# A four-layer vision tower on eight cores: later weights folded, residuals kept in PSUM, experts placed beside routers

## The chip, the cores and the metric

The kernel is one program for the 8 cores of one Trainium2 chip. The metric is the device time in microseconds (us) of the slowest core, and a smaller number is better. The engines of a core are named as in the profile: PE (TensorE), DVE (VectorE), ACT (ScalarE), POOL (GpSimd) and SP, which here only issues transfers.

## What is computed

Two independent batches go through a tokenizer and four layers. Each layer is an attention and a mixture of experts (MoE), and each adds to the residual h of 1024 tokens by 64 features, all in fp32:

```python
h = tok(x, W)                       # patches of 16 steps, stride 8, real FFT, one product
h = h + L0_attn(norm(h))            # scores (x W) x^T / 8, messages are the tokens themselves
h = h + L0_ffn(norm(h))             # 16 experts silu(x w1) * (x w2) w3, best 2 weighted
h = h + L1_attn(norm(h))            # q, k, v, relative bias on the scores, output norm
h = h + L1_ffn(norm(h))             # 8 experts gelu(x w1 + b1) w2 + b2, best 2, plus x
h = h + L2_attn(norm(h))            # 4 blocks of linear attention (8 heads) and a gelu MLP
h = h + L2_ffn(norm(h))             # 6 experts of three products, best 2, router with a hidden layer
h = h + L3_attn(norm(h))            # 8 heads of 64
h = h + L3_ffn(norm(h))             # 4 experts and a shared one
```

## The kernel before

Four cores share a batch. All four compute all 1024 tokens through the first three layers; in the last layer each takes its own 256. The tokens stand as eight tiles of 128, in two halves of four tiles. The turned tokens `xt` are one tile of 128 by 512: features of the even tiles in rows 0 to 63, of the odd tiles in rows 64 to 127.

The program is a row of stages. Each is a block of its own, at whose end all engines meet, and inside it each engine works off its own list in the order in which it is written; semaphores join the lists. No scheduler chooses anything. The stages are:

- `embed_stage`: the series comes in `PARTS` pieces by transfer, 16 tap products for each.
- `norm_stage` before every attention and MoE: DVE takes moments (L402), POOL takes the root (L418), DVE scales (L447), PE turns the tokens (L544), ACT and DVE copy them to `xt`. PE fills its waits with products of an idle tile, `keep_warm` (L232). With a `Router` the stage goes on with logits (L1023), the two best of each token on DVE in `LAST` small steps, and turning the weights (L1039) into `ct`.
- `project_stage` (L820, L825, L835) and `own_project_stage` (L902, L912): queries, keys and values, in a block between norm and attention.
- `attention_stage`: per 128 queries, scores (L622), with the bias in layer 1 (L713, from the 4 MB tile `bias_strips`, whose transfer the norm stage ahead of it issues), maximum (L723), exponentials (L689), turning (L634), values (L650).
- `swiglu_experts_stage`: for each of the 16 experts of layer 0, PE makes both products of `xt` (L1228, four instructions), spreads the expert's weights over all rows (L1252, two), and adds the down product (L1390); ACT takes the silu (L1238), DVE multiplies it by the second product (L1413) and by the spread weights (L1419).
- `pair_experts_stage` for layers 1 and 2: two experts at a time. Up product (L1282), in layer 2 a middle product (L1470), weights (L1252), DVE product (L1553), down product (L1478). The biases and the residual are products too (`biases`, L1487 and L1492), for half 0 after the first weights and for half 1 behind the last down product. ACT copies the sums (L1344), PE turns them (L1524), DVE copies them into h (L1560).
- `encoder_layers_stage`: the four blocks of layer 2, each an attention step and an MLP step. At the head of every step DVE adds PE's sums to x (L1788), POOL adds the next bias to x (L1970), and the norm follows. The keys' maximum is one DVE operation over 1024 columns (L1845); POOL divides the queries' exponentials by their sums (L1977); the MLP's down product is 32 instructions of 64 columns a block (L2100).
- `own_experts_stage` for layer 3 and the store.

The stage list around the changed places reads:

```python
norm_stage(tw, h, keep=tw.xn)
project_stage(tw, (early_part("l0_attn"), None, qt))
attention_stage(tw, "a0", groups, ...)
norm_stage(tw, h, router=Router(tw, E0, ...), norm=norm_r0)
swiglu_experts_stage(tw, h, ups, [(tw.mid, mid), (tw.late, late)], norm_l1)
norm_stage(tw, h, (...), load=(strips[:, :, :], toeplitz, tw.strips_landed), norm=norm_l1, warm=4)
```

## Time and profile before

| | |
|---|---|
| median of 3 runs | 453.44 us (451.88 to 454.42) |
| profiled execution | 446.13 us |
| its span on the slowest core (core 3) | 444.3 us |
| spans of the eight cores | 431.7 to 444.3 us |
| PE busy | 373.1 us, 84% of the span |
| of it the idle products (L232) | 77.2 us, 222 products |
| DVE busy | 226.1 us, 51% |
| ACT busy | 160.8 us, 36% |
| POOL busy | 68.2 us, 15% |
| read from memory | 14.54 MB, most of it in the first 45 us and in three later transfers |

Times are us from the start of the span of core 3. A row of the timeline gives start, duration, engine, line, operation, output and inputs, a count where several instructions in a row are one group, and in brackets how long the engine had stood idle before it and what ended that. "PEq" is the sequencer of PE. PE's share of busy time contains the idle products, so it says little about whether PE is the bound; what a stage waits for is read from the brackets.

### The profile page before, as it was taken

How to read it: one execution, taken by the hardware profiler on the slowest of the kernel's cores; microseconds unless marked ns; L12 is line 12 of the kernel's file. 1: busy time of each engine (PE TensorE's matmuls, PEld its weight loads, DVE VectorE, ACT ScalarE, POOL GpSimd, SP SyncE). 2: the span in 40 equal slices, each digit the busy share in tenths (PEclk: the TensorE clock that was granted, in tenths of full speed). 3: DMA queues.
4: the chain of work that ended last, by engine and by line, in shares of the span. 5: the costliest groups of instructions: out<-in, count | busy, mean ns of one | idle time of the engine just before them, and what ended most of it. 6: DMA issues, size and time to landing. Idle time of an engine off the chain costs nothing. (4 is left out here: it accounts for less than half of the span.)

```text
span 444.3 us, 5686 instructions; the slowest of 8 cores (431.7 to 444.3 us)
## 1 busy us (share of the span) xinstructions
PE 373.1 (84%) x2096; PEld 216.7 (49%) x2096; DVE 226.1 (51%) x623; ACT 160.8 (36%) x285; POOL 68.2 (15%) x98
## 2 busy tenths in 40 slices
PE   3778998999987499588688888888887688999987
PEld 3444564333324256353466666666663353555653
DVE  1037637666654352753464647465452356766341
ACT  1015613322221287042255453534134134664311
POOL 0010032000001100320343333434300110000120
PEclk9998999999997979999899999999869988999995
DMA  8990000900005400010000000000000000000000
GB/s 160 214 276 29 1 1 1 208 1 0 0 1 204 176 0 1 2 48 0 0 2 0 1 2 0 1 0 1 1 0 1 0 0 0 3 1 0 1 0 6
DMA packets 4326, 14.95 MB, mean 34 GB/s; under 512 B 846, under 2 KB 3278, under 8 KB 3788
## 3 DMA queue, kind: packets, MB, share of 16 engines
q1 hardware_dynamic: 4300, 14.61, 12.7%
q8 instruction: 16, 0.26, 0.2%
q14 instruction: 10, 0.08, 0.1%
HBM read 14.54 MB, written 0.07 MB: 33 GB/s over the span
## 5 line engine op out<-in xcount | busy, mean ns | idle before, releaser
L232 PE MATMUL ps<-idle 128*128 128x512 f32 x222 | 77.2, 472 | 17.8 <-PEq L592 5.3
L418 POOL TENSOR_TENSOR ln_rstd<-ln_widened,minus_half 128x4 f32<-128x4 f32 (+1 forms) x31 | 33.9, 1094 | 231.3 <-DVE ln_widened L411 231.3
L232 PEld LDWEIGHTS ps<-idle 128*128 128x128 f32 x222 | 44.7, 217 | 38.2 <-issue 16.9
L634 PEld LDWEIGHTS ps<-w_full,a_prob 128*128 128x128 f32 x256 | 29.4, 148 | 25.2 <-issue 13.8
L723 DVE TENSOR_REDUCE a_raw_max<-ps 128x1 f32<-128x1024 f32 x24 | 29.4, 1224 | 21.5 <-PE ps L622 21.3
L634 PE MATMUL ps<-w_full,a_prob 128*128 128x128 f32 x256 | 37.1, 291 | 0.5 <-DVE a_prob_t L735 0.2
L622 PE MATMUL ps<-xt,a_q 64*128 64x512 f32 x96 | 28.2, 673 | 5.1 <-ACT a_prob L689 3.8
L1228 PE MATMUL ps<-xt,early 64*128 64x512 f32 x128 | 31.8, 615 | 0.0
L1238 ACT ACTIVATE x_silus<-ps 128x1024 f32<-128x1024 f32 x16 | 16.4, 1024 | 38.1 <-PE ps L1228 38.1
L689 ACT ACTIVATE a_prob<-ps,a_nmax 128x1024 f32<-128x1024 f32 x24 | 26.9, 1121 | 7.4 <-DVE a_nmax L726 7.2
L678 ACT COPY a_prob_t<-ps 128x512 f32<-128x512 f32 x32 | 18.9, 592 | 27.1 <-PE ps L634 27.1
L1413 DVE TENSOR_TENSOR x_gt<-x_silus,ps 128x1024 f32<-128x1024 f32 x16 | 19.5, 1222 | 16.9 <-ACT x_silus L1238 16.2
L650 PE MATMUL ps<-a_prob_t,a_v 128*64 128x256 f32 x192 | 24.9, 389 | 0.2 <-ACT a_prob_t L678 0.2
L1228 PEld LDWEIGHTS ps<-xt,early 64*128 64x128 f32 x128 | 11.0, 186 | 19.3 <-issue 18.8
L1553 DVE TENSOR_TENSOR xp_hid<-xp_a,ps 128x1024 f32<-128x1024 f32 x7 | 8.5, 1221 | 22.5 <-PE ps L1252 18.6
L1419 DVE TENSOR_TENSOR x_hid<-x_gt,ps 128x1024 f32<-128x1024 f32 x16 | 19.5, 1220 | 0.5
L781 POOL TENSOR_TENSOR h<-h,a_y 128x128 f32<-128x128 f32 x12 | 5.5, 456 | 85.9 <-DVE a_y L765 85.4
L1252 PE MATMUL ps<-ct,sel 128*128 128x512 f32 x46 | 17.1, 453 | 1.8 <-PEq L480 1.8
L735 DVE COPY a_prob_t<-ps 128x512 f32<-128x512 f32 x24 | 16.4, 683 | 4.3 <-PE ps L634 4.3
L1390 PE MATMUL ps<-x_hid,w_full 128*64 128x512 f32 x64 | 17.3, 618 | 1.3 <-DVE x_hid L1419 1.3
L713 DVE CUSTOM_DVE_ANT_0 a_logits<-ps,bias_strips 128x1024 f32<-128x1024 f32 x8 | 9.8, 1223 | 13.3 <-PE ps L622 6.7
L622 PE MATMUL ps<-a_k,a_q 64*128 64x512 f32 x32 | 10.7, 758 | 6.6 <-DVE a_raw_max L713 5.5
(228 smaller groups left out, 567.9 us busy)
## 6 DMA issues: line engine op xcount, KB each, us to landing
bias_strips<-in_toeplitz SPq DMA_DIRECT2D x1, 4096.0 KB, 16.8
w_full<-in_full SPq DMA_DIRECT2D x1, 2154.5 KB, 23.3
early<-in_early SPq DMA_DIRECT2D x2, 1028.0 KB, 16.4
mid<-in_mid SPq DMA_DIRECT2D x2, 834.0 KB, 9.6
series<-in_x SPq DMA_DIRECT2D x2, 576.0 KB, 9.1
series<-in_x SPq DMA_DIRECT2D x2, 448.0 KB, 12.7
late<-in_late SPq DMA_DIRECT2D x2, 289.0 KB, 12.2
qk_rows<-in_qk SPq DMA_DIRECT2D x1, 512.0 KB, 4.4
```

Of the source, the lines that this page charges most:

```text
L232: self.nc.tensor.matmul(self.ps[:, bank, :], self.idle[:, 0:P], self.idle[:, :], start=True, stop=True)
L418: pool.tensor_tensor(self.rstd[:, t], self.widened[:, t], self.tw.minus_half[:, t], ALU.pow)\
L622: mm = nc.tensor.matmul(ps[:, S_BANK + 2 * (i % 2) + r, :], query(g, j, nt)[row], keys[row, :], start=True, stop=True)
L634: mm = nc.tensor.transpose(ps[:, T_BANK + half, k * P:(k + 1) * P], prob[:, u % 2, (4 * half + k) * P:(4 * half + k + 1) * P], tw.w("ident"))
L650: mm = nc.tensor.matmul(ps[64 * j:64 * j + 64, O_BANK + g % 2, 0:Q], value(members[j], 2 * (w % 4) + w // 4), prob_t[:, g % 2, j, w, :], s ...
L678: nc.scalar.copy(prob_t[:, g % 2, j, 4:8, nt * P:(nt + 1) * P], ps[:, T_BANK + 1, :].rearrange("p (a b) -> p a b", a=4)).then_inc(pt_secon ...
L689: nc.scalar.activation(prob[:, i % 2, :], source, ACT.Exp, bias=nmax[:, i:i + 1], scale=scale, accum_out=total[:, g, nt, j:j + 1]).then_in ...
L723: nc.vector.tensor_reduce(raw_max[:, i:i + 1], source, AX.X, ALU.max, negate=True)\
L1228: mm = nc.tensor.matmul(tw.ps[:, bank + r, :], tw.early[row, first:first + H0], tw.xt[row, :], start=True, stop=True)
L1390: mm = nc.tensor.matmul(ps[D * r:D * r + D, Y, :], tw.w("l0_w3")[:, e * D:(e + 1) * D], hid[:, e % 2, r * BANK:(r + 1) * BANK], start=(e = ...
L1413: nc.vector.tensor_tensor(gt[:, e % 2, :], silus[:, e % 2, :], tw_banks(tw, 2), ALU.mult)\
L1419: nc.vector.tensor_tensor(hid[:, e % 2, :], gt[:, e % 2, :], tw_banks(tw, 4), ALU.mult)\
```

## The change

- Series: `PARTS` is 4, and the idle products ahead of the taps are 7.
- `project_stage` and `own_project_stage` are gone. An "opening" (`QueryOpening`, `KeyOpening`, `HeadOpening`) puts the query products, and in layer 1 the key products, at the head of each attention's lists. Values are no longer made: the attention weights the normed tokens, and the value matrix is multiplied into the output matrix by a few small products behind the first scores.
- Layer 0 experts: the tokens are weighted ahead of the second product. One selector product spreads both tiles' weights over 128 by 512, DVE multiplies `xt` by it (`xs`, 128 by 512), and the second product reads `xs`; DVE's other product is then the only one over 1024 columns. The first products and silus of the first four experts lie beside the router.
- Router: a tanh replaces the exponential, the sum, the reciprocal and the product of two weights; the table of the next function is loaded at the head of the stage; idle products stand only at named steps.
- `bias_strips` has its memory from the start, and its transfer is issued in the layer 0 experts stage.
- Pair experts: all four up products of layer 1 beside the router (layer 2: two up products and a middle one). The bias is two products of 64 rows into the down sums; the residual's products come ahead of the last down product.
- Encoder: the residual is carried in PSUM. `carry` multiplies x by the identity into the banks where the next sums gather, the norm reads those banks (`take_rows`, `centre_rows`), ACT keeps a copy. POOL's bias adds are gone, biases are folded in. The key maximum is taken by halves, ACT copies the values, DVE takes half of the query division, the MLP's down product is 8 instructions of 64 rows and 256 columns and is then turned. The norm after the last step begins in the stage.
- Idle products (6) end each experts stage.

```diff
-    PARTS = 2
+    PARTS = 4
...
+            opening.products(pe)
...
+                    if i == 0:
+                        opening.wait_first(pe)
...
+    def products(self, pe):
+        self.make_queries(pe, 0)
+        for b in range(G):
+            self.make_keys(pe, b)
+        self.make_queries(pe, 1)
...
+    def wait_first(self, pe):
+        super().wait_first(pe)
+        pe.wait_ge(self.k_even.sem, self.k_even(G))
+        pe.wait_ge(self.k_odd.sem, self.k_odd(G))
+    def behind_scores(self, pe, i):
+        nc, ps = self.tw.nc, self.tw.ps
+        if i == 0:
+            for r in range(2):
+                row = slice(D * r, D * r + D)
+                nc.tensor.matmul(ps[row, self.POST, 0:D], self.value_turned[row], self.out_weights[row], start=True, stop=True)
+            nc.tensor.matmul(ps[0:D, self.SHIFT, 0:1], self.value_weights[0:D], self.affine[1][0:D], start=True, stop=True)\
+                .then_inc(self.folded.sem, 1)
+        if i == 3:
...
-        self.LAST = 16 if second_softmax else 13
+        self.LAST = 14 if second_softmax else 11
...
+            act.wait_ge(self.step.sem, self.after(at, b))
+            nc.scalar.activation(self.e2[:, half(b)], source[:, half(b)], ACT.Tanh, scale=0.5).then_inc(self.ex.sem, 1)
+        self.ups.beside_turn(act)
...
+            for k, sign in enumerate((-0.5, 0.5)):
+                ins = nc.vector.tensor_scalar(wt[:, half(b), k], self.e2[:, half(b)], sign, 0.5, ALU.mult, ALU.add)
...
+        self.tw, self.ahead, self.buffers = tw, 4, 6
...
+            def spread_over_rows(e):
+                if e >= 1:
+                    pe.wait_ge(scaled.sem, scaled(e))
+                nc.tensor.matmul(ps[:, SPREAD, :], tw.sel128[:, 2 * e:2 * e + 2, :].rearrange("p r d -> p (r d)"), tw.ct[:, :],
+                                 start=True, stop=True).then_inc(spread.sem, 1)
+            spread_over_rows(0)
+            ups.products(pe, ups.ahead)
+            spread_over_rows(1)
+            ups.weighted_products(pe, 0)
             for e in range(E0):
+                if e + 2 < E0:
+                    spread_over_rows(e + 2)
+                if ups.ahead < e + ups.ahead < E0:
+                    ups.products(pe, e + ups.ahead)
                 if e + 1 < E0:
-                    ups.products(pe, e + 1)
-                    pe.wait_ge(hid_ready.sem, hid_ready(e + 1))
-                    spread_weights(tw, tw.sel128[:, e + 1, :], spread)
+                    ups.weighted_products(pe, e + 1)
...
+                nc.vector.tensor_tensor(xs[:, e % 2, :], tw.xt[:, :], ps[:, SPREAD, :], ALU.mult).then_inc(scaled.sem, 1)
...
-                nc.vector.tensor_tensor(gt[:, e % 2, :], silus[:, e % 2, :], tw_banks(tw, 2), ALU.mult)\
-                    .then_inc(gated.sem, 1)
-                dve.wait_ge(gated.sem, gated(e + 1))
-                dve.wait_ge(spread.sem, spread(e + 1))
...
-                nc.vector.tensor_tensor(hid[:, e % 2, :], gt[:, e % 2, :], tw_banks(tw, 4), ALU.mult)\
+                nc.vector.tensor_tensor(hid[:, e % 2, :], silus[:, e % ups.buffers, :], tw_banks(tw, ups.second_bank(e)),
+                                        ALU.mult)\
...
+            sp.dma_start(strips[0][:, :, :], strips[1]).then_inc(tw.strips_landed, 16)
...
-            norm_stage(tw, h, (tw.w("l1_ln")[:, 0:1], tw.w("l1_ln")[:, 1:2]), load=(strips[:, :, :], toeplitz, tw.strips_landed),
-                       norm=norm_l1, warm=4)
+            norm_stage(tw, h, (tw.w("l1_ln")[:, 0:1], tw.w("l1_ln")[:, 1:2]), norm=norm_l1)
...
+        self.ahead, self.ahead2 = (2, 1) if second else (pairs, 0)
...
-            def biases(b):
-                kept = [h] if extra is None else [h, extra]
-                for n, rows in enumerate(kept):
-                    nc.tensor.matmul(ps[:, FINAL[b], 0:TPG * D], tw.w("ident"),
-                                     rows[:, TPG * b:TPG * b + TPG, :].rearrange("p t d -> p (t d)"),
-                                     start=(n == 0), stop=False)
-                for t in range(TPG):
-                    c = (TPG * b + t) * P
-                    nc.tensor.matmul(ps[:, FINAL[b], t * D:(t + 1) * D], tw.ct[:, c:c + P].bitcast(F32), b3,
-                                     start=False, stop=False)
...
+            def kept(b):
+                if extra is not None and b == 0:
+                    pe.wait_ge(h_kept.sem, h_kept(1))
+                if b == 1:
+                    pe.wait_ge(ups.act1.sem, ups.act1(U))
+                nc.tensor.matmul(ps[:, FINAL[b], 0:TPG * D], tw.w("ident"),
+                                 h[:, TPG * b:TPG * b + TPG, :].rearrange("p t d -> p (t d)"), start=True, stop=False)
+            spread_pair(0)
+            if two:
+                ups.middle(pe, 1)
+                ups.products(pe, 2)
+                spread_pair(1)
+                biases()
+                downs(0)
+                ups.middle(pe, 2)
+                downs(1)
+                spread_pair(2)
+                kept(0)
+                kept(1)
+                downs(2)
...
+                spread_pair(1)
+                biases()
+                downs(0)
+                spread_pair(2)
+                kept(0)
+                downs(1)
+                spread_pair(3)
+                kept(1)
+                downs(2)
+                downs(3)
...
+            if extra is not None:
+                nc.vector.tensor_tensor(h[:, :, :], h[:, :, :], extra[:, :, :], ALU.add).then_inc(h_kept.sem, 1)
...
+            def norm_of_sums(m):
+                n, s = G * m, [sums(m - 1, b) for b in range(G)]
+                wait_sums(dve, m - 1, 0)
+                norm.take_rows(s[0], 0)
+                norm.join(dve, 0, n)
+                norm.centre_rows(dve, s[0], 0, n)
+                wait_sums(dve, m - 1, 1)
+                norm.take_rows(s[1], 1)
+                norm.join(dve, 1, n + 1)
+                norm.scale(dve, normed, 0, n)
+                norm.centre_rows(dve, s[1], 1, n + 1)
+                norm.scale(dve, normed, 1, n + 1)
...
-                    bias = tw.r(f"l2_b2{layer}" if which else f"l2_bo{layer}")
-                    pool.tensor_tensor(x[:, tiles(b), :], x[:, tiles(b), :], rows_over(bias, TPG), ALU.add)\
-                        .then_inc(bias_added.sem, 1)
...
+            def carry(m, b):
+                if m:
+                    pe.wait_ge(x_kept.sem, x_kept(G * (m - 1) + b + 1))
+                else:
+                    pe.wait_ge(x_made.sem, x_made(b + 1))
+                kept = [x] if m < 2 * LAYERS - 1 else [x, h]
+                for n, rows in enumerate(kept):
+                    if m % 2:
+                        nc.tensor.matmul(ps[:, OUT + b, LOW], tw.w("ident"), rows[:, tiles(b), :].rearrange("p t d -> p (t d)"),
+                                         start=(n == 0), stop=False)
+                        continue
+                    for par in range(2):
+                        nc.tensor.matmul(ps[:, QV + 2 * b + par, 0:KP * D], tw.w("ident"),
+                                         by_pair(rows[:, tiles(b), :])[:, :, par], start=True, stop=False)
             for layer in range(LAYERS):
                 r = G * layer
...
+                def down(b, c):
+                    pe.wait_ge(gelu_made.sem, gelu_made(2 * (r + b) + (2 if b == 0 else c + 1)))
+                    for par in range(2):
+                        mm = nc.tensor.matmul(ps[row(par), YT + b, LOW], w2[:, c * D:(c + 1) * D], hid[:, b, c, par, :],
+                                              start=(c == 0), stop=(c == 1))
+                    if c == 1:
+                        mm.then_inc(yt_made.sem, 1)
+                def turn_sums(b):
+                    kept = yt_second if b else yt_first
+                    pe.wait_ge(kept.sem, kept(layer + 1))
+                    for k in range(KP):
+                        mm = nc.tensor.matmul(ps[:, OUT + b, k * P:(k + 1) * P], yt[:, b, k * P:(k + 1) * P], tw.w("ident"),
+                                              start=False, stop=(k == KP - 1))
+                    mm.then_inc(out_made.sem, 1)
```

PE at the opening of the attention of layer 1, before. L544 turns the tokens, L820 and L825 make queries and keys, L835 the values, L622 the scores, L634 turns the probabilities; a branch is the end or the beginning of a block.

```order
L544 MATMUL ps<-w_full,xn 128x128 x4
L480 UNCONDITIONAL_BRANCH
L814 UNCONDITIONAL_BRANCH
L820 MATMUL ps<-xt,mid 128x256 x2
L825 MATMUL ps<-xt,mid 64x256 x2
L820 MATMUL ps<-xt,mid 128x256 x2
L825 MATMUL ps<-xt,mid 64x256 x2
L835 MATMUL ps<-mid,xt 128x64 x8
L811 UNCONDITIONAL_BRANCH
L609 UNCONDITIONAL_BRANCH
L622 MATMUL ps<-a_k,a_q 128x512 x6
L634 MATMUL ps<-w_full,a_prob 128x128 x8
```

The same place after the change:

```order
L569 MATMUL ps<-w_full,xn 128x128 x4
L503 UNCONDITIONAL_BRANCH
L633 UNCONDITIONAL_BRANCH
L857 MATMUL ps<-xt,mid 128x256 x2
L949 MATMUL ps<-xt,mid 64x256 x4
L857 MATMUL ps<-xt,mid 128x256 x2
L649 MATMUL ps<-a_k,a_q 128x512 x2
L988 MATMUL ps<-mid 64x64 x2
L989 MATMUL ps<-w_full,mid 64x1
L649 MATMUL ps<-a_k,a_q 128x512 x4
L664 MATMUL ps<-w_full,a_prob 128x128 x8
```

One block end and the eight value products are gone; three small weight products stand behind the first scores.

PE at the end of the pair experts of layer 1, before. L1252 spreads weights, L1478 is the down product, L1487 and L1492 add residual and biases, L1524 turns the sums.

```order
L1252 MATMUL ps<-ct,sel_1 128x512 x2
L1478 MATMUL ps<-xp_hid,w_full 64x512 x2
L1487 MATMUL ps<-h,w_full 128x256
L1487 MATMUL ps<-xn,w_full 128x256
L1492 MATMUL ps<-w_full,ct 128x64 x4
L1524 MATMUL ps<-w_full,xp_yt 128x128 x4
```

The whole stage after the change (L1776 spreads weights, L1783 is the bias, L1791 the down product, L1801 the residual, L1833 the turning):

```order
L1776 MATMUL ps<-ct,sel_1 128x512 x4
L1783 MATMUL ps<-ct,w_full 64x512 x2
L1791 MATMUL ps<-xp_hid,w_full 64x512 x2
L1776 MATMUL ps<-ct,sel_1 128x512 x2
L1801 MATMUL ps<-h,w_full 128x256
L1791 MATMUL ps<-xp_hid,w_full 64x512 x2
L1776 MATMUL ps<-ct,sel_1 128x512 x2
L1801 MATMUL ps<-h,w_full 128x256
L1791 MATMUL ps<-xp_hid,w_full 64x512 x4
L1833 MATMUL ps<-w_full,xp_yt 128x128 x4
L236 MATMUL ps<-idle 128x512 x6
```

Nothing stands any more between the last down product and the turning, and the up products have left the stage.

PE in the MLP step of an encoder block, before. L1992 turns the tokens, L2077 is the up product, L2100 the down product, L232 idle products.

```order
L232 MATMUL ps<-idle 128x512 x9
L1992 MATMUL ps<-w_full,en_normed 128x128 x2
L232 MATMUL ps<-idle 128x512
L2077 MATMUL ps<-xt,mid 128x256 x4
L1992 MATMUL ps<-w_full,en_normed 128x128 x2
L232 MATMUL ps<-idle 128x512
L2077 MATMUL ps<-xt,mid 128x256 x4
L2100 MATMUL ps<-w_full,en_hid 128x64 x16
```

The same step after the change (L2352 carries x, L2338 turns the tokens, L2460 is the up product, L2468 the down product, L2478 turns its sums):

```order
L236 MATMUL ps<-idle 128x512 x3
L2352 MATMUL ps<-x,w_full 128x256
L236 MATMUL ps<-idle 128x512 x2
L2338 MATMUL ps<-w_full,en_normed 128x128 x2
L236 MATMUL ps<-idle 128x512
L2338 MATMUL ps<-w_full,en_normed 128x128 x2
L2460 MATMUL ps<-xt,mid 128x256 x8
L2468 MATMUL ps<-en_hid,w_full 64x256 x8
L2478 MATMUL ps<-w_full,en_yt 128x128 x2
L2352 MATMUL ps<-x,w_full 128x256
L2478 MATMUL ps<-w_full,en_yt 128x128 x2
```

Both halves are turned ahead of the up products now, the down product has half as many instructions, and four turnings and two carries have come in.

## Rows read from the trace of the kernel before

**Rows 1.** Cores: span and mean granted TensorE clock.
```profile
core 3: 444.3 us, clock 0.942
```
**Rows 2.** Window over router 2: length, PE busy, granted clock, DMA share, GB/s.
```profile
316.50:332.20 15.70, 14.34 (x56) 0.67 0.00 1
```
**Rows 3.** Timeline of the embedding, and the page's DMA issues (KB, us to landing).
```profile
18.97 3.22 PEld L317 LDWEIGHTS ps<-series,taps 128*64 128x64 f32 x32 [0.57 <-DMA series<-in_x]
22.69 0.62 ACT L287 COPY embed_t<-ps 128x256 f32<-128x256 f32 x1 [3.18 <-PE ps L317]
...
series<-in_x SPq DMA_DIRECT2D x2, 448.0 KB, 12.7
```
**Rows 4.** Timeline at the opening of the attention of layer 0.
```profile
28.68 0.42 DVE L512 COPY xt<-ps 128x256 f32<-128x256 f32 x1 [0.53 <-PE ps L544]
...
32.45 1.99 PE L622 MATMUL ps<-xt,a_q 64*128 64x512 f32 x8 [0.30 <-PEq L811]
```
**Rows 5.** Timeline: router 0, one of its DVE steps, and one period of its experts.
```profile
71.70 0.24 DVE L1171 TENSOR_TENSOR rt_weight<-rt_e,rt_weight 128x4 f32<-128x4 f32 x2
...
85.02 0.73 PE L1252 MATMUL ps<-ct,sel 128*128 128x512 f32 x2
...
85.68 1.08 PE L1390 MATMUL ps<-x_hid,w_full 128*64 128x512 f32 x4
...
86.69 1.99 PE L1228 MATMUL ps<-xt,early 64*128 64x512 f32 x8
...
88.60 0.73 PE L1252 MATMUL ps<-ct,sel 128*128 128x512 f32 x2
```
**Rows 6.** Timeline from the norm of layer 1 to its first scores with bias.
```profile
136.00 4.74 PE L232 MATMUL ps<-idle 128*128 128x512 f32 x12 [2.32 <-PEq L1360]
...
138.00 0.43 DVE L447 TENSOR_TENSOR xn<-ln_xc,ln_rstd 128x256 f32<-128x256 f32 x1 [0.64 <-POOL ln_rstd L418]
...
140.58 0.60 PE L544 MATMUL ps<-w_full,xn 128*128 128x128 f32 x4
...
146.74 1.99 PE L622 MATMUL ps<-a_k,a_q 64*128 64x512 f32 x8 [1.12 <-PEq L811]
...
152.94 1.22 DVE L713 CUSTOM_DVE_ANT_0 a_logits<-ps,bias_strips 128x1024 f32<-128x1024 f32 x1 [6.53 <-DMA bias_strips<-in_toeplitz]
```
**Rows 7.** Timeline: pair experts of layer 1, first and fourth DVE product, and h.
```profile
200.27 1.22 DVE L1553 TENSOR_TENSOR xp_hid<-xp_a,ps 128x1024 f32<-128x1024 f32 x1 [1.44 <-PE ps L1252]
...
211.01 1.22 DVE L1553 TENSOR_TENSOR xp_hid<-xp_a,ps 128x1024 f32<-128x1024 f32 x1 [1.93 <-PE ps L1252]
...
215.80 0.42 DVE L1560 COPY h<-ps 128x256 f32<-128x256 f32 x1 [3.57 <-PE ps L1524]
```
**Rows 8.** Timeline: head of the second encoder block, its key maximum, the next two heads.
```profile
241.68 0.42 DVE L1788 TENSOR_TENSOR x<-x,ps 128x256 f32<-128x256 f32 x1 [3.15 <-PE ps L2100]
...
248.81 1.22 DVE L1845 TENSOR_REDUCE en_km<-ps 128x1 f32<-128x1024 f32 x1 [0.78 <-PE ps L2003]
...
256.10 0.42 DVE L1788 TENSOR_TENSOR x<-x,ps 128x256 f32<-128x256 f32 x1 [1.01 <-PE ps L2066]
...
265.56 0.42 DVE L1788 TENSOR_TENSOR x<-x,ps 128x256 f32<-128x256 f32 x1 [3.15 <-PE ps L2100]
```
**Rows 9.** The tile ln_rstd: count, ns min/median/max, first and last start.
```profile
L447 DVE TENSOR_TENSOR en_normed<-ln_xc,ln_rstd x16: 407/439/786, 219.5 to 308.1; 128x256 f32<-128x256 f32 x16
```
**Rows 10.** Timeline: pair experts of layer 2.
```profile
341.94 1.22 DVE L1553 TENSOR_TENSOR xp_hid<-xp_a,ps 128x1024 f32<-128x1024 f32 x1 [5.36 <-PE ps L1252]
...
352.26 0.42 DVE L1560 COPY h<-ps 128x256 f32<-128x256 f32 x1 [3.14 <-PE ps L1524]
```
**Rows 11.** Timeline at the opening of the attention of layer 3.
```profile
359.26 0.43 DVE L512 COPY xt<-ps 128x256 f32<-128x256 f32 x1 [1.87 <-PE ps L544]
...
366.55 1.99 PE L622 MATMUL ps<-xt,a_q 64*128 64x512 f32 x8 [1.06 <-PEq L893]
```
**Rows 12.** Timeline: four score products of layer 1 at the lower clock level.
```profile
158.14 2.08 PE L622 MATMUL ps<-a_k,a_q 64*128 64x512 f32 x4
```

1096 lines of the change are left out of this document (637 added, 459 removed).

## The prediction, made blind

> **What bounds the kernel now.** I read the cores first. The profiled execution took 446.1 us and core 3, whose span of 444.3 us sets it, had a mean granted clock of 0.942 [rows 1]. In the rows the clock stands at one of two levels, 2.4 and 1.2 GHz, so the lower one held for 2 x (1 - 0.942) x 444.3 = about 52 us. Router 2 is one such place: its window shows 0.67 [rows 2].
>
> Then I went through the timeline stage by stage, because PE's 84% hides two different things. In the attentions and in the experts of layer 0, PE's own products fill the time. Everywhere else PE waits for a chain through DVE, ACT and POOL, or for a block to begin, and idle products fill the wait. A saving counts there only if it shortens the chain. So each term below is read between two points that the chain must pass. The durations come from this one execution; the median of the shown runs stands 453.4 - 446.1 = 7.3 us above it, and I add that at the end.
>
> **The series.** The last transferred piece is half the series. Its taps begin at 18.97, when the transfer has landed, and end at 22.69, so 3.7 us of taps follow the last byte [rows 3]. With four pieces a quarter follows, 1.85 us. The bytes are the same and the queues work them off at the same rate; if smaller transfers cost more, the gain goes, and 0 is the other bound. **1.9.**
>
> **Opening of attention 0.** Tokens ready at 28.68 + 0.42 = 29.10, first scores at 32.45: 3.35 us, with a block's end and six idle products in it [rows 4]. What must remain is four products of 256 columns (a quarter of the time of the eight of 512, 0.5), a copy of 0.42 and three hand-overs, some 1.6 in all. **1.7**, bounds 1 and 2.5.
>
> **Router 0 and its experts.** A period of the experts is 88.60 - 85.02 = 3.58 us, and PE has no gap in it: weights 0.66 (85.02 to 85.68), down product 1.01 (to 86.69), both products 1.91 [rows 5]. Two thirds of the weights' time stay for one selector product, 0.45; the period becomes 0.45 + 1.01 + 1.91 = 3.37. DVE has 1.22 and a half-width product of about 0.7 in it, 1.9 in sum, and stays behind PE. Sixteen periods give 3.4. Four first products (0.95 each) go beside the router in place of one expert's two: 1.9 more, for PE ran idle products there. One last wait for DVE costs back some 0.1. The router loses two steps of 0.24 and half of its turning and copying; I take 1.6, bounds 0.5 and 2. Together **6.8**, bounds 4 and 8.
>
> **Norm of layer 1.** The second half is normed at 138.43, but PE turns it only at 140.58, behind twelve idle products that took 4.74 us at the lower clock [rows 6]. Nine stand there now; the six in the stage before end while DVE adds. **1.5**, bounds 0 and 2.15.
>
> **Opening of attention 1.** The first scores with bias begin on DVE at 152.94 and wait for the transfer of the bias tile; the first four of the eight score products, half of 1.99, are done at 147.8 [rows 6]. The tile is now asked for a whole experts stage earlier, so 5.1 us go. Next is the opening itself: turned at 141.18, scores at 146.74, 5.56 us. Queries, keys and queries (1.5 us of products, copies mostly beside them), the copy to `xt` and the hand-overs need 3.4. The products that fold the weights stand between the first scores and the next; I charge 0.5. 5.1 + 2.1 - 0.5 = **6.7**, bounds 5 and 8.
>
> **Pair experts of layer 1.** The four DVE products begin from 200.27 to 211.01, one per 3.58 us, though each takes 1.22 [rows 7]. PE between two of them then holds only weights 0.66 and a down product 1.01, and at two of them a residual product or the bias: 1.85 on average, so 3 x 1.85 = 5.6 for 10.7, which is 5.1 saved. Behind the last down product, residual and bias products stood ahead of the turning; they give 1.6. DVE's residual add is ahead of everything and hides under the first weights. **6.7**, bounds 4 and 7.5.
>
> **Encoder.** The attention step lasts 256.10 - 241.68 = 14.42 us and the MLP step 265.56 - 256.10 = 9.46 [rows 8]. From an attention step go: x's add (0.42, here and in the MLP step), half of the key maximum of 1.22, the values' copy from DVE's list, and half of POOL's division. The scaling of the norm takes 439 ns in the median and up to 786 [rows 9]; the long ones lie under POOL's bias add, and 0.35 of each goes. I sum 2.1 for the attention step. The MLP step gains the same 0.8 at its head and gives some back: up products now wait for both halves, and the sums are copied and turned. I take 0.45. Four blocks: 10.2, and 0.3 from the norm that begins inside the stage. **10.5.** Bounds 7, if copying x on ACT and carrying it delay each step by 0.4, and 13.
>
> **Router 2 and the pair experts of layer 2.** h is there at 352.26, 20.0 us after the end of the router's window at 332.2 [rows 2]; DVE's middle product waited 5.36 us [rows 10]. PE's work left in the stage: three weights 2.0, three down products 3.0, two middle products 3.9, one up product 1.1, bias and residual 1.0; 11 us, and 1.1 to h. That is **8.0** less, with 0.3 of it in the router, bounds 5.5 and 9.
>
> **Norm and opening of layer 3.** The norm, with the same idle products at the lower clock, gives 0.8. From tokens ready at 359.69 to scores at 366.55 are 6.86 us [rows 11], of which query products, a copy and hand-overs keep 2.5; 0.4 go to folding. **4.8** together, bounds 3 and 5.5. Router 3 and its experts: two steps shorter, but ACT's up activations now stand ahead of the exponential; 0.
>
> The sum is 1.9 + 1.7 + 6.8 + 1.5 + 6.7 + 6.7 + 10.5 + 8.0 + 4.8 = 48.6 us. 446.1 - 48.6 = 397.5 on this execution; with the 7.3 it is **404.8 us**.
>
> **Rivals.** First, DVE and POOL hold each other up: the query division is now on both at once, each with two inputs in SBUF. The trace has the sign of it in rows 9: 786 beside 439 ns. The same excess of 0.35 a block makes 1.4 us, so 406.2. The Trainium skill states such a rule (SBUF — State Buffer, "SBUF: two separate sides"): of a DVE operation with two SBUF inputs and a GpSimd operation that reads SBUF, the one that begins first holds a shared port pair and the other waits. By that rule, the bias adds that go are a gain as I counted it.
>
> Second, the chain of the experts is not hidden: weights 0.45, tokens 0.7, second product 0.95, DVE 1.22 and down product 1.01 in a row are 4.3 a period. For it speaks that only two `xs` and two `hid` are there; against it, that weights are spread two experts ahead. 16 x 0.93 = 15 more: 420.
>
> Third, the clock: with other stretches of dense and idle work, lower stretches fall elsewhere. Four score products take 2.08 us at the lower level [rows 12], and 1.0 at the upper [rows 6]. 22 us more at it, on PE's path, cost 11: 416.
>
> Fourth, on the other side: the experts of layer 0 run at the lower level throughout, because PE has no gap there and the router ahead is fuller too. 16 x 3.37 = 54 us more: 459, slower than before. It decides from the point where the lower level holds 97 us more of PE-bound running than today, 49 of them lost. Against it: that stage is as dense now and mostly granted 2.4 GHz, as its 1.99 for eight products shows [rows 5].
>
> Fifth, the change does little: the bias tile still lands late, since three transfers queue ahead of it, and carried residuals cost what they save. 12 to 15 us of the sum remain: 440.
>
> **Chances.** Forecast 0.56, ports 0.14, chain 0.12, clock 0.12, lower level in the experts 0.03, little 0.03. Within 0.5%, which is about what a measurement of this kernel can tell from no change, ends only a mix of the last two: 0.01. Faster 0.96, slower 0.03. Of the unknown costs, the encoder's bounds (-2.5 to +3.5) and the others' weigh most; added in squares they give 6 either way. The range of 395 to 418 takes in these and the clock's case, and leaves the chain's, the last two and a better clock outside.
>
> **What would show it.** A period of 3.37 in the experts of layer 0, PE without a gap. The first DVE product with bias 1.2 us after its scores. Heads of encoder blocks 21.3 us apart. Pair experts with DVE products 1.9 apart, and turning right behind the last down product. Wrong would be: DVE waiting for weights in the experts; PE waiting for ACT's copy of x ahead of a carry; DVE operations of twice their length beside POOL; or a mean clock well under 0.94.

## The result, and the profile after

The change takes 406.08 us (median of 5 runs, 394.68 to 414.03), the kernel before 453.44 (median of 5, 450.60 to 455.46). The forecast was 404.8, with 395 to 418. The profiled execution took 394.68 us against 446.13. The runs of the change lie so far apart because in three of the five a pair of cores is slowed (in a later trace such pairs show a granted clock of 0.81, which is neither of the two levels, from 14 to 174 us); the rows, stretches and mean spans below leave such cores out, and so does the ratio to the kernel before of 0.874, with a 95% interval of 0.862 to 0.887.

The cores of the change (span, mean granted clock), to be read against [rows 1]: the slowest, and the others nearly as long.

```profile
core 3: 389.0 us, clock 0.974
...
core 6: 392.8 us, clock 0.965
```

I cut the span at the first statistics inside each norm's own block (L402 before, L416 in the change). From attention 0 on these are the second half's, because the stage ahead takes the first half's. The columns "before" and "now" are the slowest core of the profiled execution, core 3 before and core 6 now; each sums to its span. The column "mean less" is the same difference between the means of all eight cores.

| Stretch | before | now | less | mean less | forecast |
|---|---|---|---|---|---|
| start to norm of layer 0 | 24.78 | 20.93 | 3.9 | 3.8 | 1.9 |
| norm and attention 0 | 39.66 | 37.91 | 1.8 | 1.4 | 1.7 |
| router 0 and its experts | 71.56 | 64.68 | 6.9 | 6.8 | 6.8 |
| norm and attention 1 | 51.72 | 39.98 | 11.7 | 9.6 | 8.2 |
| router 1 and pair experts | 30.79 | 24.53 | 6.3 | 6.2 | 6.7 |
| encoder, router 2, pair experts | 136.46 | 125.70 | 10.8 | 13.6 | 18.5 |
| norm and attention 3 | 69.21 | 61.82 | 7.4 | 6.6 | 4.8 |
| router 3 to the end | 20.15 | 17.27 | 2.9 | 0.2 | 0 |
| sum | 444.3 | 392.8 | 51.5 | 48.2 | 48.6 |

Now the rows. First the embedding (timeline, core 6): the taps of the last piece begin 1.9 us earlier than in [rows 3], and the copy behind them follows after 2.0 us in place of 3.7. The opening of attention 0 has 1.64 us between tokens (24.82 + 0.42) and scores, against 3.35 in [rows 4].

```profile
17.05 1.20 PE L322 MATMUL ps<-series,taps 128*64 128x128 f32 x18 [0.56 <-DMA series<-in_x]
...
19.07 0.39 ACT L292 COPY embed_t<-ps 128x128 f32<-128x128 f32 x1 [2.14 <-PE ps L322]
...
24.82 0.42 DVE L535 COPY xt<-ps 128x256 f32<-128x256 f32 x1 [0.53 <-PE ps L569]
...
26.88 1.99 PE L649 MATMUL ps<-xt,a_q 64*128 64x512 f32 x8 [0.18 <-DVE a_q L873]
```

A period of the experts of layer 0, from first product to first product: 78.10 - 74.75 = 3.35 us, against 3.58 in [rows 5]. PE goes from one row to the next without a gap, and one selector product (0.49) stands where there were two.

```profile
74.75 1.13 PE L1442 MATMUL ps<-xt,early 64*128 64x512 f32 x4
75.71 1.02 PE L1442 MATMUL ps<-x_xs,early 64*128 64x512 f32 x4
76.67 1.08 PE L1688 MATMUL ps<-x_hid,w_full 128*64 128x512 f32 x4
77.68 0.49 PE L1672 MATMUL ps<-ct,sel 128*128 128x512 f32 x1
78.10 1.13 PE L1442 MATMUL ps<-xt,early 64*128 64x512 f32 x4
```

From the norm of layer 1 to the first scores with bias. Against [rows 6], the idle products take 2.31 us for nine (upper clock) and not 4.74 for twelve; the second half is normed at 125.95 and turned at once; and DVE's first bias product waits 0.77 us for PE, where it waited 6.53 for the transfer. The 4 MB of the tile land 20.6 us after their issue, now under the experts.

```profile
123.52 2.31 PE L236 MATMUL ps<-idle 128*128 128x512 f32 x9 [1.10 <-PEq L1646]
...
125.52 0.43 DVE L470 TENSOR_TENSOR xn<-ln_xc,ln_rstd 128x256 f32<-128x256 f32 x1 [0.64 <-POOL ln_rstd L432]
125.67 0.38 PE L569 MATMUL ps<-w_full,xn 128*128 128x128 f32 x2
...
129.83 1.13 PE L649 MATMUL ps<-a_k,a_q 64*128 64x512 f32 x4
...
130.99 1.22 DVE L748 CUSTOM_DVE_ANT_0 a_logits<-ps,bias_strips 128x1024 f32<-128x1024 f32 x1 [0.77 <-PE ps L649]
```

The four DVE products of layer 1's pair experts, with h behind them: 5.25 us from the first to the last start (176.49, in a row of two, to 181.74), against 10.74 in [rows 7].

```profile
176.49 2.35 DVE L1856 TENSOR_TENSOR xp_hid<-xp_a,ps 128x1024 f32<-128x1024 f32 x2
...
179.63 1.22 DVE L1856 TENSOR_TENSOR xp_hid<-xp_a,ps 128x1024 f32<-128x1024 f32 x1 [0.80 <-PE ps L1776]
...
181.74 1.22 DVE L1856 TENSOR_TENSOR xp_hid<-xp_a,ps 128x1024 f32<-128x1024 f32 x1 [0.88 <-PE ps L1776]
...
185.31 0.42 DVE L1864 COPY h<-ps 128x256 f32<-128x256 f32 x1 [2.35 <-PE ps L1833]
```

The heads of encoder blocks on core 3 of the same execution, which answer to [rows 8] (241.68 and 265.56, 23.88 apart): 21.37.

```profile
209.20 0.50 DVE L416 BATCH_NORM_STATS2 ln_moments<-ps 128x6 f32<-128x128 f32 x2 [1.01 <-PE ps L2478]
...
230.57 0.50 DVE L416 BATCH_NORM_STATS2 ln_moments<-ps 128x6 f32<-128x128 f32 x2 [1.01 <-PE ps L2478]
```

On core 6 two of the blocks take 24.7 and 24.8 us in place of 21.4. The windows (length, then busy time and count of PE, PEld, DVE, ACT and POOL, granted clock, DMA share, GB/s) show why: the same work, DVE and ACT as busy as in a short block, and a clock of 0.79; each has one stretch of some 10 us at the lower level.

```profile
209.70:234.40 24.70, 22.33 (x144) 16.27 (x143) 12.67 (x43) 12.78 (x28) 4.73 (x6) 0.79 0.00 1
234.40:259.20 24.80, 22.29 (x144) 16.40 (x143) 12.67 (x43) 12.77 (x28) 4.73 (x6) 0.79 0.00 1
259.20:280.80 21.60, 18.85 (x145) 13.40 (x144) 12.59 (x42) 12.44 (x27) 4.74 (x6) 1.00 0.00 1
```

The tile `ln_rstd` (count, ns min/median/max, first and last start) against [rows 9]: the scaling takes 425 ns and never more than 452, where 786 stood.

```profile
L470 DVE TENSOR_TENSOR en_normed<-ln_xc,ln_rstd x16: 417/425/452, 189.0 to 274.9; 128x256 f32<-128x256 f32 x16
```

The timeline of layer 2's pair experts on core 6, to be read against [rows 10]: the last of the three DVE products waits 4.26 us, and h follows at 311.02, 30.2 us after the last sums of the encoder (280.80), where it was 38.9.

```profile
298.52 1.22 DVE L1856 TENSOR_TENSOR xp_hid<-xp_a,ps 128x1024 f32<-128x1024 f32 x1 [1.43 <-PE ps L1776]
301.96 1.22 DVE L1856 TENSOR_TENSOR xp_hid<-xp_a,ps 128x1024 f32<-128x1024 f32 x1 [2.22 <-PE ps L1776]
307.44 1.22 DVE L1856 TENSOR_TENSOR xp_hid<-xp_a,ps 128x1024 f32<-128x1024 f32 x1 [4.26 <-PE ps L1776]
311.02 0.42 DVE L1864 COPY h<-ps 128x256 f32<-128x256 f32 x1 [2.35 <-PE ps L1833]
```

At the opening of attention 3 tokens are ready at 317.11 (316.69 + 0.42) and scores begin at 319.47: 2.36 us against 6.86 in [rows 11].

```profile
316.69 0.42 DVE L535 COPY xt<-ps 128x256 f32<-128x256 f32 x1 [0.53 <-PE ps L569]
...
319.47 1.13 PE L649 MATMUL ps<-xt,a_q 64*128 64x512 f32 x4
```

My theory at this point: the waits went as forecast, and what the sum misses is the clock, which rises where idle products now fill the ends of stages and falls in the encoder. The rival: the sum misses work and waits that I mis-sized, and the clock only follows. So the mechanisms stand in the trace, but several stretches miss their terms: on the mean of eight cores the start, layer 1's attention and layer 3's norm and attention give 1.4 to 1.9 us more, and the encoder with what follows gives 4.9 less. The experiments take the parts apart; in all but two of them the kernel is the change, run again or with one edit (the two say so), and a stretch with a name of a stage is a row of the table. The change's own stretches repeat within 0.1 us from execution to execution where the clock does the same: attention 1 took 39.98 on both cores read above and 39.98 in another run.

### The profile page after: what moved, and what is told of

The parts are those of the page before. It is cut to its first block and busy times, and to the rows that moved or that the text cites. A ratio compares the mean times of both kernels' runs of the same rounds, so it can differ in the third digit from the quotient of the medians.

```text
span 392.8 us, 5655 instructions; the slowest of 8 cores (384.8 to 392.8 us)
## 1 busy us (share of the span) xinstructions
PE 343.6 (87%) x2101; PEld 199.3 (51%) x2101; DVE 208.5 (53%) x602; ACT 165.1 (42%) x307; POOL 53.5 (14%) x77
## 3 DMA queue, kind: packets, MB, share of 16 engines
q1 hardware_dynamic: 4364, 14.20, 13.6%
## 5 line engine op out<-in xcount | busy, mean ns | idle before, releaser
L236 PE MATMUL ps<-idle 128*128 128x512 f32 x167 | 54.4, 454 | 12.0 <-PEq L616 5.3
L236 PEld LDWEIGHTS ps<-idle 128*128 128x128 f32 x167 | 32.4, 207 | 23.5 <-issue 13.8
L682 PE MATMUL ps<-a_prob_t,xn 128*64 128x256 f32 x256 | 32.9, 388 | 0.2 <-issue 0.2
L712 ACT COPY a_prob_t<-ps 128x512 f32<-128x512 f32 x32 | 18.9, 590 | 25.3 <-PE ps L664 25.3
L1724 DVE TENSOR_TENSOR x_hid<-x_silus,ps 128x1024 f32<-128x1024 f32 x16 | 19.5, 1221 | 16.4 <-PE ps L1442 15.1
L682 PEld LDWEIGHTS ps<-a_prob_t,xn 128*64 128x64 f32 x256 | 16.4, 136 | 9.9 <-issue 3.5
L1442 PE MATMUL ps<-xt,early 64*128 64x512 f32 x64 | 17.6, 636 | 0.5 <-ACT x_silus L1468 0.5
L1442 PE MATMUL ps<-x_xs,early 64*128 64x512 f32 x64 | 16.9, 605 | 0.0
L820 POOL TENSOR_TENSOR h<-h,a_y 128x128 f32<-128x128 f32 x12 | 5.5, 456 | 74.8 <-DVE a_y L801 74.3
L1714 DVE TENSOR_TENSOR x_xs<-xt,ps 128x512 f32<-128x512 f32 x16 | 11.0, 687 | 4.0 <-PE ps L1672 3.7
L649 PEld LDWEIGHTS ps<-xt,a_q 64*128 64x128 f32 x96 | 7.6, 188 | 10.9 <-issue 5.4
L2243 ACT ACTIVATE xt<-ps,w_full 128x256 f32<-128x256 f32 x12 | 6.8, 564 | 14.2 <-PE ps L2338 13.8
## 6 DMA issues: line engine op xcount, KB each, us to landing
bias_strips<-in_toeplitz SPq DMA_DIRECT2D x1, 4096.0 KB, 20.6
```

Of the source, the lines that this page charges most:

```text
L236: self.nc.tensor.matmul(self.ps[:, bank, :], self.idle[:, 0:P], self.idle[:, :], start=True, stop=True)
L649: mm = nc.tensor.matmul(ps[:, S_BANK + 2 * (i % 2) + r, :], query(g, j, nt)[row], keys[row, :], start=True, stop=True)
L682: mm = nc.tensor.matmul(ps[64 * j:64 * j + 64, O_BANK + g % 2, 0:Q], value(members[j], 2 * (w % 4) + w // 4), prob_t[:, g % 2, j, w, :], s ...
L712: nc.scalar.copy(prob_t[:, g % 2, j, 4:8, nt * P:(nt + 1) * P], ps[:, T_BANK + 1, :].rearrange("p (a b) -> p a b", a=4)).then_inc(pt_secon ...
L1442: mm = nc.tensor.matmul(tw.ps[:, bank + r, :], tw.early[row, first:first + H0], tokens[row, :], start=True, stop=True)
L1724: nc.vector.tensor_tensor(hid[:, e % 2, :], silus[:, e % ups.buffers, :], tw_banks(tw, ups.second_bank(e)), ALU.mult)\
```

## Experiments on the parts of the gain

**The series in two parts.**

```
-    PARTS = 4
+    PARTS = 2
```

> The change with the series in two pieces again. In the trace of the change the first norm begins at 19.8 to 20.9 us, 3.9 to 5.0 us earlier than before (24.8 on core 3); my term was 1.9, from the taps of the last piece alone. Theory A, taps alone: the last taps take 3.7 us and not 1.97, the norm begins 1.8 us later, at 21.6 to 22.7, and the last piece lands at the same time, 17.0. Theory B, smaller transfers also land earlier: the last piece lands at 18.9 as before, and the norm begins 3.7 us later, at 23.5 to 24.7.

Measured: 395.53 us; mean span of the eight cores 392.1 against 388.4. The last piece's taps begin at 17.23 (core 2) and 18.11 (core 6), against 17.05, and the copy follows after 3.72 us, as before the change. The norm begins at 23.04 and 23.93, against 19.76 and 20.93.

```profile
17.23 1.08 PE L322 MATMUL ps<-series,taps 128*64 128x256 f32 x8 [1.15 <-DMA series<-in_x]
...
20.95 0.61 ACT L292 COPY embed_t<-ps 128x256 f32<-128x256 f32 x1 [4.22 <-PE ps L322]
```

The four parts are worth 3.1 us on the mean of eight cores (norm at 23.58 against 20.46): 1.7 of taps behind the last byte (the term), 0.2 of copy, and the rest an earlier landing (the last taps begin at 17.78 against 16.60 in the mean, 18.11 against 17.05 on core 6), which I had not counted. That lies between the two theories. Some 0.6 us between this kernel's norm and that of before (24.21 in the mean) is left over; other edits at the start or another execution may be the reason.

**The bias tile asked for late**, at the norm of layer 1 as before the change.

```
-            sp.dma_start(strips[0][:, :, :], strips[1]).then_inc(tw.strips_landed, 16)
...
-            norm_stage(tw, h, (tw.w("l1_ln")[:, 0:1], tw.w("l1_ln")[:, 1:2]), norm=norm_l1)
+            norm_stage(tw, h, (tw.w("l1_ln")[:, 0:1], tw.w("l1_ln")[:, 1:2]), load=(strips[:, :, :], toeplitz, tw.strips_landed), norm=norm_l1)
```

> The change with the bias tile's transfer issued in the norm stage of layer 1 again. Theory A, the transfer is simply late: issued at about 123.5 and 16.8 us on its way as before, it lands at 140.3, while the first scores are made at 129.8; DVE's first product with bias waits 9.3 us beyond today's 131.0, and the span grows by 9.3. Theory B, the pause also lets the clock fall behind it: a stretch of 4 to 8 us at the lower level follows the wait, as at 153 to 161 us before, and the span grows by 9.3 plus 2 to 4. Theory C, the attention catches up some of it: under 7.

Measured on core 6: attention 1 takes 48.42 us against 39.98, 8.4 more. DVE waits 6.69 us for the tile:

```profile
134.10 1.22 DVE L748 CUSTOM_DVE_ANT_0 a_logits<-ps,bias_strips 128x1024 f32<-128x1024 f32 x1 [6.69 <-DMA bias_strips<-in_toeplitz]
```

PE idles with it (on core 6 for 5.86 us, to 135.38), and on all six cores that can be compared the clock is low for 7 to 10 us, beginning within that idle time; on core 6 from 131 to 142, where the window shows 0.53:

```profile
131.00:142.00 11.00, 6.62 (x22) 3.63 (x23) 5.19 (x12) 4.79 (x9) 0.31 (x1) 0.53 0.12 42
```

DVE begins 6 us later than the scores allow (they are made by 128.1), and the remaining 2.4 go with the lower clock. On the six cores attention 1 grows by 7.7 to 10.6 us, of which 1.2 to 2.4 are not the wait. So theory B has the kind of loss right and both of its sizes too high. In the kernel before the same thing stood there (a fall that begins at 147 to 154 on seven of its eight cores), and my term had priced only the wait.

**The opening's products in a block of their own**, ahead of the attention's block. What they compute stays.

```
+        with nc.Block() as ahead:
+            @ahead.tensor
+            def _(pe):
+                opening.products(pe)
...
-            opening.products(pe)
```

> The change with the query and key products and their copies of each attention in a block of its own, nothing else moved. Theory A, the block's end and beginning are a good part of what the openings gained: the first scores of each of the three attentions begin 0.9 to 1.2 us later, 3 us together. Theory B, the copies were what the scores waited for and the block costs nothing: under 0.3 each, 1 us together.

Measured: from tokens to scores 2.39 to 2.43 us against 1.64 in attention 0 (2.91 on one core at the lower clock), and from the start of DVE's last copy to `xt` to scores 4.33 against 3.35 in attention 1, 4.00 against 2.78 in attention 3: 0.8 + 1.0 + 1.2 = 3.0 us, the expected size. The whole is 397.27 us, mean span 392.1 against 388.4; part of the rest is the clock, which is low for 10 us in attention 0 on three cores. A block's end between two dependent products costs about 1 us in this kernel.

**One expert's first products ahead of the router's end in place of four.**

```
-        self.tw, self.ahead, self.buffers = tw, 4, 6
+        self.tw, self.ahead, self.buffers = tw, 1, 6
```

> The change with the first product of one expert of layer 0 beside the router, not of four. Theory A, only PE's work is moved: three pairs of products (0.95 each) come into the stage, 2.9 us, and the period of 3.35 us stays. Theory B, silu and DVE's product are hidden only because the first products are far ahead: PE waits for DVE in each period, the period becomes 3.8 or more and the stage 8 us longer.

Measured: the stretch takes 69.4 to 72.2 us on six cores (71.37 on core 6) against 64.68, in the mean 6.2 more. The period is still 3.36 (83.05 - 79.69, and again to 86.41) and PE has no gap in it. So 3 x 0.95 = 2.9 us are the products that moved into the experts. For the other 1.9 to 4.6 the windows show the cause: on core 6 PE is busy for 4.84 of 8 us beside the router, and then the clock is low for 10 of the next 11 us of expert work. The third row is the first window of core 6 in the change, where PE is busy for 7.47.

```profile
59.00:67.00 8.00, 4.84 (x33) 3.13 (x33) 6.29 (x50) 2.93 (x6) 3.64 (x4) 1.00 0.00 0
67.00:78.00 11.00, 10.14 (x23) 3.10 (x23) 4.90 (x8) 1.40 (x2) 0.00 (x0) 0.53 0.63 142
...
59.00:67.00 8.00, 7.47 (x45) 4.11 (x45) 6.29 (x50) 4.46 (x8) 3.64 (x4) 1.00 0.00 1
```

All six cores compared show this stretch, and none of the change's does. The products ahead thus pay twice: for their own time, and by keeping PE busy through the router.

**The division of the queries on GpSimd alone**, which tests the rival of the ports.

```
-                dve.wait_ge(q_inv.sem, q_inv(r + 2))
-                normed_queries(nc.vector, 1).then_inc(q_dve.sem, 1)
...
+                    pool.wait_ge(q_inv.sem, q_inv(G * (m // 2) + 2))
+                    normed_queries(pool, 1).then_inc(q_dve.sem, 1)
```

> The division of the queries by their lengths in the encoder, which the change splits between GpSimd (0.77 us of each span, L2120) and VectorE (0.49 us beside it), goes to GpSimd in both halves. Theory A (the split is worth what it saves in order, both operations on the path): the second half is ready 0.77 us after the first in place of 0.49 us, so that the scores of the second half begin some 0.3 to 0.8 us later in each of the four blocks, and the block period at the upper clock goes from 21.37 to 21.7 to 22.2 us, 1.3 to 3.2 us in all. Theory B (the two engines slow each other on their common port, so that the split gives nothing): GpSimd's operations get shorter than 0.77 us when VectorE doesn't divide beside them, and the period stays within 0.2 us of 21.37.

Measured: 395.26 us, mean span 388.6 against 388.4. The first two rows are of the change, the third of this kernel (timeline, core 3); an operation of GpSimd takes some 0.38 us in either (0.77 for two, 1.50 for four).

```profile
240.06 0.77 POOL L2120 TENSOR_TENSOR en_qn<-en_qe,en_qiv 128x128 f32<-128x128 f32 x2 [6.72 <-DVE en_qiv L2194]
...
240.68 0.50 DVE L2120 TENSOR_TENSOR en_qn<-en_qe,en_qiv 128x128 f32<-128x128 f32 x2
```

```profile
243.09 1.50 POOL L2120 TENSOR_TENSOR en_qn<-en_qe,en_qiv 128x128 f32<-128x128 f32 x4 [6.73 <-DVE en_qiv L2194]
```

The divisions begin 21.38 us apart from block to block, against 21.37. So both theories miss in part. The engines do not slow each other here, and the rows say why this is a weak test of it: VectorE begins its divisions at 240.68, when GpSimd's end at 240.83, so that the two overlap for 0.15 us. The rival's loss didn't come; what a longer overlap of the two would cost is not shown. And the split saves nothing either: the second half, which ends 0.8 us later in its order, is not what the scores wait for. It is an edit at zero in the change.

## Experiments on the clock

In the kernel before, the lower level shows on every core behind the experts, where PE waits for copies and adds (at 131 to 140 and at 212 to 222), and at router 1 (at 178 to 191). By the mean clocks of the eight cores it held for 22 to 52 us a core, 35 in the mean. In the change it holds for 8 to 27, 16 in the mean: at 25 to 35 (opening of attention 0), at 160 to 168 (router 1), in the encoder once on six cores, twice on core 6 and not at all on core 4, and for the last 1 to 4 us.

**The six idle products behind each experts' sums taken out.**

```
-            tw.keep_warm(IDLE, 6)
...
-            tw.keep_warm(IDLE, 6)
```

> The change without the six idle products at the end of each experts stage (three places). Theory A, they keep the clock: the engine then stands idle for some 3 us at each of these stage ends, the lower level comes back at the norms of layers 1, 2 and 3 (before: 4 to 8 us long each), 12 to 18 us more of it a core, and the span grows by 4 to 8 us. Theory B, the falls of before had other causes (the wait for the bias tile, other stages): no new stretches, the span within 1 us.

Measured: on cores 0 to 3, lower stretches are back behind the experts of layer 0 (between 119 and 130, three of them), in the encoder's first block (between 186 and 210, three) and behind layer 2's experts (between 307 and 319, all four), 16 to 36 us in sum. Attention 1 takes 41.3 to 43.5 us on the three cores with a fall ahead of it and 39.98 on the one without. Norm and attention 3 take 63.0 to 63.2 us against 61.82. The mean span of all cores of this kernel that can be compared is 392.2 against 389.3 of the change's. The idle products are worth some 3 us, less than the 4 to 8 expected; 1.6 and 1.2 stand in these two stages, and the rest goes with the falls in the encoder, which differ from core to core in any case.

**The same two sets put into the kernel before**, without anything else of the change.

```
+            tw.keep_warm(2, 6)
...
+            tw.keep_warm(1, 6)
```

> The kernel before with one thing of the change, six idle products at the end of each experts stage. Theory A, these products hold the clock: the lower stretches at 133 to 140, 218 to 222 and 355 to 359 us are gone, the one behind the wait for the bias tile stays, 12 us less of lower level, the span 4 to 6 us shorter. Theory B, the falls had other causes: same stretches, span within 1 us, or up to 1 us longer where idle products delay the turned tokens.

Measured: the stretches at 131 to 140 and at 212 to 222 are gone on all eight cores; those at the bias wait (146 to 159) and behind router 1 (180 to 198) stay. The median is 449.01 us (446.42 to 453.92) against 453.82 of the kernel before on that chip, but by the cores that can be compared (mean span 435.7 on six, against 436.6 on the eight of [rows 1]'s execution) it is 1 us. So the falls go with so small an edit, and the 4 to 6 us expected of it don't come. Norm and attention 3 take 67.2 us in the mean against 68.4. Attention 1 takes 50.3 against 49.6: the bias tile still lands late, so what the norm gains there is waited away.

**Idle products in three more waits of each encoder block.**

```
+                tw.keep_warm(1, 1)
                 pe.wait_ge(k_first.sem, k_first(layer + 1))
...
+                tw.keep_warm(1, 1)
                 pe.wait_ge(k_second.sem, k_second(layer + 1))
...
+                tw.keep_warm(1, 1)
                 turn_queries(0)
```

> The change with three idle products more in each attention step of the encoder, in the waits for the turned keys and the divided queries. In the change two blocks of core 6 took 24.7 and 24.8 us, the others 21.4, because PE ran at the lower level in them. Theory A, gaps in the attention step let the clock fall: all blocks take 21.4 to 21.8 us on all cores, the slowest core gains 3 to 6. Theory B, the falls come whatever PE does there: one or two blocks a core still take 24.7, and the idle products cost 0.2 to 0.5 a block.

Measured: 397.80 and 398.17 us, mean span 393.1. Every core still has a fall of 10 to 15 us in the encoder, and the blocks at the upper clock are longer, 21.81 us against 21.37: the three products stood in PE's way for 0.44 us a block.

**All idle products of the encoder taken out** (seven places).

```
-                tw.keep_warm(WARM[0], 1)
...
-                tw.keep_warm(WARM[1], 3)
```

> All idle products of the encoder's blocks are taken out (7 places of 1 to 3 products); the work stays. Theory A (they hold the upper clock in the blocks' waits): more than the one block in four shows a stretch at the lower clock, such a block taking about 24.7 us in place of 21.37, so that the encoder grows by 3 to 7 us. Theory B (they change nothing for the clock): the fall stays one per encoder on most cores, and the encoder is as long or up to 1 us shorter than in the change (92.77 us with one fall or two half ones).

Measured: the encoder's stretch takes 128.3 to 140.1 us on the eight cores, 133.3 in the mean, against 119.0 to 125.7, 121.8 in the mean, in the change. Cores 4 and 5, the shortest, show the lower level in six to eight pieces there; over the whole span it holds for 37 to 72 us on six cores. The median is 428.88 us (426.50 to 430.83, 6 runs). One block of core 4 as a window:

```profile
220.60:244.70 24.10, 18.71 (x131) 13.56 (x132) 12.66 (x43) 12.65 (x27) 4.77 (x7) 0.86 0.00 1
```

Theory A has the direction, and its 3 to 7 us are too few: the mean is 11.5 us longer. The encoder's idle products hold the upper clock in its waits, though they don't hold it everywhere.

## Experiments on what was left

**The order of layer 2's pair experts**: the third pair's up products ahead of the second's middle ones, and its middle products ahead of the biases and the first down product. ACT's list follows the first of these.

```
+                ups.products(pe, 2)
                 ups.middle(pe, 1)
-                ups.products(pe, 2)
                 spread_pair(1)
+                ups.middle(pe, 2)
                 biases()
                 downs(0)
-                ups.middle(pe, 2)
                 downs(1)
```

> In the stage of the pair experts over two layers (router 2), the up products of the third pair are issued ahead of the middle products of the second. Theory A (the 4.26 us for which VectorE's third product waits in the change stem from where its up products stand in TensorE's order): that wait falls to some 2.5 us, h of the stage is written about 1.7 us earlier (30.2 us from the last sums of the encoder to h becomes about 28.5), and the whole becomes 1 to 2 us shorter, at the limit of what can be told. Theory B (TensorE's sum of work in the stage sets its end, and the wait of VectorE is only its idle time): h comes within 0.5 us of where it was.

Measured: 395.39 us, mean span 389.4. The third DVE product still waits 4.38 us, and from the first to h it is 13.23 us in place of 12.49 (307.17 - 294.68 on core 3 of the change): 0.7 longer. Theory A is wrong. The timeline of this kernel's core 0:

```profile
290.91 1.22 DVE L1856 TENSOR_TENSOR xp_hid<-xp_a,ps 128x1024 f32<-128x1024 f32 x1 [1.43 <-PE ps L1776]
294.96 1.22 DVE L1856 TENSOR_TENSOR xp_hid<-xp_a,ps 128x1024 f32<-128x1024 f32 x1 [2.83 <-ACT xp_a L1559]
300.56 1.22 DVE L1856 TENSOR_TENSOR xp_hid<-xp_a,ps 128x1024 f32<-128x1024 f32 x1 [4.38 <-PE ps L1776]
304.14 0.42 DVE L1864 COPY h<-ps 128x256 f32<-128x256 f32 x1 [2.35 <-PE ps L1833]
```

**The last version: the third pair's weights spread ahead of the down products too, and 20 idle products behind attention 1.** The first edit goes on top of the order of the run before.

```
+                ups.products(pe, 2)
                 ups.middle(pe, 1)
-                ups.products(pe, 2)
                 spread_pair(1)
+                ups.middle(pe, 2)
                 biases()
+                spread_pair(2)
                 downs(0)
-                ups.middle(pe, 2)
                 downs(1)
-                spread_pair(2)
...
-                            lambda pool: (scale_encoder_weights(tw, pool), branch.beside(pool)), branch, norm_r1, warm=8,
+                            lambda pool: (scale_encoder_weights(tw, pool), branch.beside(pool)), branch, norm_r1, warm=20,
```

> Two edits in separate stages. In the pair experts over two layers the spreading products of the third pair stand ahead of the down products of the first two, and its up products ahead of the second's middle ones. Theory A, formed on the run before (the third DVE product waits for its spreading products, which stand last in TensorE's order): from the first DVE product (L1856) to h (L1864) 10.5 to 11.5 us in place of 12.49. Theory B (work of the stage, not its order): 12.3 us or more. And behind the attention of layer 1 TensorE gets 20 idle products in place of 8. Theory A (the wait of 4 us there lets the clock fall, as in 11 profiles): the stretch at the lower clock at 160 to 168 us is gone on every undisturbed core, and from norm r1 to norm r2's first statistics 24.3 in place of 24.5 to 25.3 us, or up to 1 us less; Theory B: it stays. In all 0 to 3 us less than the change, undisturbed executions 392 to 396 us.

Measured for the first edit: 12.95 us from first product to h. The third product now waits for a down product (L1791), which must have read the place in `xp_hid` that it writes (timeline, core 2):

```profile
298.31 1.22 DVE L1856 TENSOR_TENSOR xp_hid<-xp_a,ps 128x1024 f32<-128x1024 f32 x1 [3.58 <-PE ps L1791]
302.42 0.42 DVE L1864 COPY h<-ps 128x256 f32<-128x256 f32 x1 [2.88 <-PE ps L1833]
```

Twice the order was turned and h came later, by 0.7 and 0.5 us. The first time the wait stayed as it was, the second time it only changed what it waits for: PE has the same work to do ahead of the last product, and with two places in `xp_hid` that product stands behind the first down product too. Theory B has it so far, though the delays lie at or just beyond its half microsecond; a third place, or an order with the first down product earlier, was not tried.

For the second edit, the lower clock at 160 to 168 is gone on all six cores compared, and router 1 with its experts takes 23.10 us against 24.4 to 25.3 on the eight cores of the change (24.53 on core 6), 1.3 to 2.2 less and more than either theory asked. The first two windows are core 2 of this kernel and the third, for comparison, core 6 of the change:

```profile
156.00:162.00 6.00, 4.95 (x24) 3.79 (x22) 4.80 (x16) 0.00 (x0) 2.21 (x3) 1.00 0.01 3
162.00:168.00 6.00, 5.39 (x37) 3.67 (x37) 3.94 (x28) 2.38 (x6) 2.88 (x5) 1.00 0.28 87
```

```profile
162.00:168.00 6.00, 4.46 (x15) 3.28 (x17) 2.72 (x9) 1.86 (x3) 3.84 (x6) 0.72 0.26 90
```

Two of its cores (2 and 7) have no fall in the encoder at all, with the encoder's code unchanged; they need 119.5 us from the encoder's start to the norm of layer 3, with 0.5 of it from the first edit. In the change core 4 has no fall either and takes 119.0, against 122.3 with one (core 3) and 125.7 with two (core 6): 3.3 us each. The other four do show falls in it, three of them between 192 and 205, where the change had none. In all: 393.76 us (mean span 388.2) against 392.57 to 395.67 (388.1 to 389.8) of the change. That is the same. What router 1 gives, the other stage and the encoder's falls take back in part.

The change itself, run again:

> The change once more, as the measure for the next three on the same chip. Lower level of the clock in the trace: some 15 to 28 us a core, in the first units of the attentions 0 and 3, in router 1 and in one or two places of the encoder; none at the norms of layers 1 and 3, where all cores had it before. Nothing differs between the theories here.

It gave a median of 414.18 us (392.57 to 416.49, 5 runs) against 453.82 of the kernel before, and attention 1 took 39.98 us once more. The two medians of the change differ by 8 us, its lowest times by 2.

## Why the prediction was right, and where it was not

The time: 406.08 against 404.8. That the two lie 1.3 us apart is luck: the five executions of the change lie 19 us apart for a reason that no term of mine holds, and the two shortest, 394.68 and 395.67, lie at the lower edge of my range. The sum is the better test: 48.6 us stand against 51.5 between the two profiled spans and 48.2 between the means of their eight cores. But the misses cancel in it:

- **Series, 1.9.** 3.9 came. The four parts alone give 3.1 (first experiment): the taps behind the last byte are as worked out, but I held the landing fixed, and it comes earlier as well. The term was mis-sized; the bound that it needed was on the upper side.
- **Opening of attention 0, 1.7.** 1.8, and 1.64 us between tokens and scores against my 1.6.
- **Router 0 and experts, 6.8.** 6.9, with a period of 3.35 against 3.37. But the explanation was short of half: without the products ahead, the clock falls and costs another 1.9 to 4.6 us, which my 1.9 for them did not hold.
- **Norm and attention 1, 8.2.** 11.7 came on core 3 and core 6, 8.1 between core 6 before (48.10) and core 6 now. The waits went as forecast; what I left out is the clock. On core 3 it was low for some 11 us of this stretch before and not at all now until its end. The experiment with the late tile puts wait and clock back together, 8.4 on core 6.
- **Pair experts of layer 1, 6.7.** 6.3, of which the stretch at the lower clock at router 1 takes some 1.4 back, as the last experiment shows. The DVE products are 5.25 us apart against my 5.6.
- **Encoder, 10.5, and layer 2, 8.0.** The step that failed is the encoder's. A block at the upper clock takes 21.37, as forecast (21.3), though split differently: attention 12.9 where I had 12.3, MLP 8.5 where I had 9.0. But I took the clock of the blocks as given. Before the change none of core 3's blocks had a fall but the first; now up to two do, and one of 10 us costs 3.3 us. From its first statistics to its last sums the encoder took 94.84 us before and takes 92.77 (core 6, two falls) or 89.43 (core 3, one): 86.1 without (core 4), so 8.7 structurally against 10.5, and 2.1 as it came on core 6. The missing 1.8 are not in the period, which I had, but at the ends: the first block went from 23.2 to 21.7 us, 1.5 less in place of 2.55, the last one is 0.3 longer than the others, and the 0.3 for the norm that begins inside do not show. Layer 2's experts gave 8.7 from the last sums to h against my 8.0, at a clock of 1.00 where [rows 2] show 0.67; their third DVE product still waits.
- **Norm and opening of layer 3, 4.8.** 7.4 on core 3 to core 6, 5.8 between cores 6. The opening is 2.36 us against my 2.5; the rest is again a lower stretch at the norm that is gone.
- **Router 3 and its experts, 0.** Structurally 0: 17.1 (core 6) before and 17.27 now. The 2.9 in the table are core 3's lower clock in its last 12 us before.

Of the rivals, the ports' one did not come: no scaling of the encoder's norm takes over 452 ns, and the divisions, which overlap for 0.15 us only, are as long as expected. The 786 ns before the change, which stood at the scalings that ran beside GpSimd's bias adds, are gone with them. The Trainium skill's rule on the shared port pair ("SBUF — State Buffer", section "SBUF: two separate sides") agrees with that. The chain of the experts is hidden: DVE waits for PE or ACT, and PE waits for DVE only once, 0.37 us at the last down product. The clock, to which I gave 0.12 as a loss of 22 us at the lower level, went the other way: 8 to 27 us now against 22 to 52 before. On the mean of eight cores that is 35 us before and 16 now, so some 9 us of PE's time, which my terms price only where they stand on rows at the lower clock; the encoder loses up to 7 us inside it. So part of what the work of the encoder did not give, the clock of other stages gave, and the runs do not part the two for every stage. The gains of the pair experts and of the encoder's steps themselves are read from rows alone: no run takes them back.

The 7.3 us from the execution to the median was no property of the kernel. From the lowest time to the median the two sets of runs of the change show 11.4 and 21.6. By the profiled executions alone the forecast was 397.5 and came out at 394.7.

What stays open: why one encoder block in four falls, on another core another one and on core 4 none, though all run the same instructions in the same order. More idle products there do not remove it, and none makes it general. Whether a longer stage ahead of it moves it is not shown: cores without a fall are there with it (the last version) and without it (the change).

## What to carry to other kernels

Where a critical transfer, a block's end or a router's chain leaves TensorE idle, price the clock with the wait: here, on core 6, the bias tile's wait was 6 us and the clock 2.4, the three products moved from beside the router 2.9 and the clock 3.8. Fill such a wait with idle products that end before it does; where they stand in front of waiting work they cost what they take. And compare stretches between fixed instructions, core by core: they told differences of half a microsecond that the totals hid.

## What I had not expected of the hardware

- The lower level can come within a wait or behind it: at router 1 PE of core 6 ran no product from 159.2 to 163.5, and the lower level begins at 164.3, with products again (the window from 162 to 168 shows 0.72). On core 3 PE's wait ends at 162.2, and there it begins at 161, inside.
- The same code gave blocks of 21.37 or 24.7 us on different cores of one execution, and encoders with what follows of 119.0 to 125.7 us.
- Fully dense expert work ran at the lower level for 7 to 14 us behind the router on all six cores compared once three experts' first products were taken from beside it, and never in the change.
